# Four graph layers on one core: sums written back into their PSUM banks, the norm's small steps and all attention lows on GpSimd, leaky relu in one pass, and a new order of the units

## The chip, the cores and the metric

The program runs on one core of a Trainium2 chip. The metric is the device time of one execution in microseconds (us). The core's engines are named as in its profile: PE (TensorE, matmuls and transposes; PEld is its weight load), DVE (VectorE), ACT (ScalarE), POOL (GpSimd) and SP (SyncE, which issues the DMAs). Each engine works off its own list of instructions in order, and semaphores hold an instruction until what it needs is done.

## The reference

There are 16 graphs with 512 nodes and 256 features each, and a 512x512 weighted adjacency per graph. Four layers follow each other, each added to its input and normalized over the features:

```
x = _layernorm(x + _L0_gnn_ref(...))   # GCN: relu(adj @ (x W) + b) twice, then adj @ (x W3) + b3
x = _layernorm(x + _L1_gnn_ref(...))   # GAT, one head
x = _layernorm(x + _L2_gnn_ref(...))   # SAGE: relu([x, (adj @ x) / deg] @ W^T)
x = _layernorm(x + _L3_gnn_ref(...))   # 8 heads: tanh(A * (Xc Xp^T)) @ Xp, relu

# GAT
e = leaky_relu(Wh @ a[:256] + swapaxes(Wh @ a[256:], 1, 2), 0.2)
attention = softmax(where(adj > 0.5, e, NEG_INF), axis=1)
out = elu(attention @ Wh)
# layernorm
(x - mean) / sqrt(var + 1e-5)
```

All data is float32.

## The kernel before

**Precision.** Almost every product is made of three passes. A float32 value is split into a high part, a copy as `f32r` (ACT writes it, names with H), and a low part, the value minus the high one (DVE or POOL subtracts, names with L). `product` (L813) then issues high by high, high by low and low by high into one PSUM bank. So nearly every unit of PE work is followed by an ACT copy out of its bank and a subtraction (`low`, L606, on DVE), before the next unit may start.

**Units and stages.** A graph's work is cut into units with short names. Layer 0 (`aT` turns the adjacency, `a0`, `w0`, `s1`, `a1`, `s2`, `a2` are its products, `r` and `h` its relu and high copy), the first norm `n1`; layer 1 (`d` the two score columns with a scratch tile `el`, `dg` and `bc` broadcast them over the rows, `z` the leaky relu, `m` masks it and takes the maximum, `e` exp, `p` the high part of the exponentials, `pL` their low part, `wv` the values scaled by 1/sum, `at` the product, `y` its split, `hp` the product with W, `er`, `ex` and DVE's `er`, `at` the elu and the residual sum), the norm `n2`; layer 2 (`zT` turns x, `G` and `A` multiply by the two halves of W, `ag` is adj times G, DVE's `u` scales it by 1/deg and adds A, DVE's `ag` applies relu and adds x), the norm `n3`; layer 3 (`vT`, `Xp`, `Xc`, `Xn` transposes, `S0` to `S7` scores, each multiplied by the adjacency on DVE and put through tanh on ACT in two halves, `PV0` to `PV7`, `T`), the norm `n4`, and the store.

**Who sets the order.** Each engine has a list in `ORDER`, written out. An entry such as `2.S3` is unit `S3` of the graph two ahead of the turn. `walk` goes through the list once per turn, so that up to five graphs are in work at once, and one turn finishes one graph. `BANK` says which PSUM bank a PE unit writes and which reads of other units must be over first (`free`). Only the eight PSUM banks, and one copy of nearly every SBUF tile, tie the stages to each other beyond the data itself.

**A norm.** For two of the four row tiles at a time, DVE's `moments` takes `bn_stats` and `bn_aggr` (L611, L615), adds epsilon to the variance (`veps`, L618) and negates the mean (`nmean`, L619). POOL's `norm` raises `veps` to the power -0.5 (L343), and applies both to the two tiles (L347).

**Leaky relu.** ACT writes `E = relu(0.8 * bank + w2col)` (L482) from the bank of `bc`, and `wh1 = 0.2 * bank` (L467). POOL adds `wh1` to each of the four mask tiles (L380, units `z0` to `z3`), and DVE adds the mask tile to `E` and takes the maximum (L674).

**Lows of the attention.** POOL makes `pL1` and `pL3` (L384), DVE makes `pL0` and `pL2` (L606).

Of the kernel before, what the change touches and what calls it, by code (L numbers as in the profile page):

```python
# [32 lines left out]
    """,
    "vector": """
        3.m3 4.g0.0 4.g0.1 3.rs 3.pL0 3.rdeg 2.vT0 2.vT1 3.pL2 3.wv0 3.wv1 2.Xl0 4.h0.0 4.h0.1 2.Xl1 3.y0 2.Xc0
        4.s1.0 2.S0.0 2.S0.1 4.s1.1 2.S1.0 2.S1.1 3.y1 4.h1.0 2.S2.0 2.S2.1 2.Xc1 4.h1.1 3.er0 2.S3.0 2.S3.1
        3.at0 4.s2.0 4.s2.1 2.S4.0 2.S4.1 3.n2.0 3.er1 2.S5.0 2.S5.1 3.at1 3.n2.1 2.S6.0 2.S6.1 4.a2.0 4.n1.0
        4.a2.1 2.S7.0 2.S7.1 4.n1.1 3.zT0 3.zT1 2.T0 4.d0 2.T1 3.G0 2.n4.0 3.G1 4.d1 4.dg 2.n4.1 3.u0 3.ag0
        3.n3.0 4.m0 5.aT0 5.aT1 5.aT2 5.aT3 4.m1 3.u1 3.ag1 3.n3.1 4.m2
# [965 lines left out]
```

## Time and profile before

| | before |
|---|---|
| median of 3 runs | 1375.19 us (1373.68 to 1377.18) |
| profiled execution: its own time, its span | 1376.97 us, 1375.2 us |
| PE busy | 1213.4 us, 88% |
| DVE busy | 1081.7 us, 79% |
| ACT busy | 849.9 us, 62% |
| POOL busy | 788.5 us, 57% |
| mean granted TensorE clock | 0.967 of full speed |

Busy time of PE counts the modelled ends of pipelined matmuls, so it hides small gaps. What limits a program of this kind is read from the waits of the engine that has the most work in one turn. A turn is found in the trace as the distance between two executions of the same unit for neighbouring graphs. The span is the 16 turns with those that fill and empty the pipeline.

### The profile page before, as it was taken

The page shows a single profiled execution, that of the slowest core. Times are in us where ns is not written, and L with a number is a line of the kernel's source. Part 1 is how long each engine was busy: PE and PEld are TensorE (multiplying, and loading weights), DVE is VectorE, ACT ScalarE, POOL GpSimd, SP SyncE. Part 2 cuts the span into 40 slices and gives each one's busy share as a digit, 9 for nine tenths or more (in the row PEclk, how much of TensorE's full clock was granted, in tenths as well). Part 3 has the DMA queues.
Part 4 walks back from the last instruction along what each step waited for, and adds up shares of the span by engine and source line. Part 5 has one row for each costly group of instructions (what it writes and reads, how often), then busy time and mean ns, then how long its engine had stood idle before and what let it go on. Part 6 is the DMA issues. An engine that isn't in the chain of part 4 may idle for free.

```text
span 1375.2 us, 23302 instructions
## 1 busy us (share of the span) xinstructions
PE 1213.4 (88%) x8470; PEld 921.8 (67%) x8470; DVE 1081.7 (79%) x2228; ACT 849.9 (62%) x1425; POOL 788.5 (57%) x729
## 2 busy tenths in 40 slices
...
DMA packets 30769, 37.05 MB, mean 27 GB/s; under 512 B 4672, under 2 KB 22208, under 8 KB 30656
## 3 DMA queue, kind: packets, MB, share of 16 engines
...
## 4 chain that ended last, share of the span: by engine, by line
PE 43%; DVE 26%; POOL 19%; issue 9%; ACT 1%; DMA 1%; POOLq 0%; DVEq 0%; SPq 0%
PE PS L813 31%; DVE attn L757 7%; POOL mask L380 6%; POOL x L347 6%; PE PS L955 6%; DVE stats L611 4%; POOL rstd L343 4%; PE PS L968 3%; POOL sL L357 2%; DVE el L662 2%; DVE zL L606 2%; PE PS L830 2%; DVE mv L615 1%; DVE x L763 1%; DVE x L640 1%
## 5 line engine op out<-in xcount | busy, mean ns | idle before, releaser
L757 DVE TENSOR_TENSOR attn<-PS,adjF 128x1024 f32<-128x1024 f32 x256 | 301.0, 1217 | 55.1 <-PE PS L955 55.0
L546 ACT ACTIVATE attn<-attn 128x1024 f32<-128x1024 f32 x256 | 267.0, 1054 | 94.4 <-DVE attn L757 88.5
L369 POOL TENSOR_TENSOR mask<-adjH,adjL 128x512 f32<-128x512 f32 x64 | 84.9, 1336 | 204.5 <-PE PS L813 201.9
L391 POOL TENSOR_TENSOR adjF<-adjH,adjL 128x512 f32<-128x512 f32 x64 | 86.7, 1364 | 193.4 <-DVE attn L757 192.1
L347 POOL TENSOR_SCALAR x<-x,nmean,rstd 128x256 f32<-128x256 f32 x256 | 180.8, 716 | 13.4
L343 POOL TENSOR_TENSOR rstd<-veps,mhalf 128x2 f32<-128x2 f32 x128 | 97.5, 762 | 126.2 <-DVE nmean L619 123.1
L968 PE MATMUL PS<-attn,A 128*32 128x512 f32 x1024 | 137.4, 609 | 4.2 <-ACT pvR L552 2.1
L374 POOL TENSOR_SCALAR mask<-mask 128x512 f32<-128x512 f32 x64 | 125.2, 1957 | 5.7
L813 PE MATMUL PS<-adjH,sH 128*128 128x512 f32 x256 | 106.1, 415 | 15.9 <-DVE adjL L606 14.4
L813 PE MATMUL PS<-adjL,sH 128*128 128x512 f32 x256 | 101.6, 397 | 0.0
L813 PE MATMUL PS<-adjH,sL 128*128 128x512 f32 x256 | 101.3, 396 | 0.0
L611 DVE BATCH_NORM_STATS2 stats<-x 128x6 f32<-128x256 f32 x256 | 95.7, 415 | 2.3
L380 POOL TENSOR_TENSOR mask<-mask,wh 128x512 f32<-128x512 f32 x64 | 94.1, 1496 | 5.1 <-ACT wh L467 5.1
L813 PE MATMUL PS<-gH,adjH 128*128 128x256 f32 x256 | 80.0, 312 | 17.4 <-DVE gL L606 17.4
L830 PE MATMUL PS<-ident,x 128*128 128x128 f32 x256 | 43.3, 309 | 58.9 <-POOL x L347 52.0
L955 PEld LDWEIGHTS PS<-XcH,XpH 32*128 32x128 f32 x512 | 24.7, 182 | 102.1 <-issue 58.5
L606 DVE TENSOR_TENSOR xTL<-hid,xTH 128x512 fp32r<-128x512 f32 x64 | 44.4, 714 | 51.7 <-ACT xTH L458 51.7
L813 PE MATMUL PS<-wH,xTH 128*128 128x256 f32 x256 | 77.2, 302 | 7.2 <-DVE xTL L606 7.2
L830 PEld LDWEIGHTS PS<-ident,x 128*128 128x128 f32 x256 | 31.4, 156 | 75.4 <-POOL x L347 59.0
L813 PE MATMUL PS<-sgH,zH 128*128 128x256 f32 x256 | 76.3, 298 | 5.0 <-DVE zL L606 4.9
L813 PE MATMUL PS<-sH,adjH 128*128 128x256 f32 x256 | 75.4, 295 | 1.6 <-DVE sL L606 1.5
L955 PE MATMUL PS<-XcH,XpH 32*128 32x512 f32 x512 | 64.9, 496 | 12.1 <-DVE attn L757 11.1
...
## 6 DMA issues: line engine op xcount, KB each, us to landing
...
raw<-in_L_gnn_C SPq DMA_DIRECT2D x8, 4.0 KB, 1.7
```

Of the source, the lines that this page charges most:

```text
L343: pool.tensor_tensor(rstd[i][:, half], veps[i][:, half], mhalf[:, half], ALU.pow)\
L347: last = pool.tensor_scalar(dst[:, t, :], src[:, t, :], nmean[i][:, t:t + 1], rstd[i][:, t:t + 1], ALU.add, ALU.mult)
L374: pool.tensor_scalar(mask[:, m, :], mask[:, m, :], 0.5, NEG_INF, ALU.is_le, ALU.mult)\
L380: pool.tensor_tensor(mask[:, t, :], mask[:, t, :], wh1[:], ALU.add).then_inc(pool_z.sem, 1)
L391: pool.tensor_tensor(adjF[:, m, :], f32(adjH[p][:, m, :]), f32(adjL[p][:, m, :]), ALU.add)\
L546: act.activation(a[:], a[:], ACT.Tanh).then_inc(act_S.sem, 1)
L611: last = dve.bn_stats(stats[i][:, t, :], rows[:, t, :])
L757: dve.tensor_tensor(attn[(2 * i + j) % 4][:], PS[:, first:first + 2, :], adjF[:, m:m + 1, :].broadcast_to([P, 2, N]), ALU.mult).then_inc(d ...
L813: last = pe.matmul(dst, a, c, start=(i == 0), stop=(i == n - 1))
L830: last = pe.transpose(bank(unit)[:, n * P:(n + 1) * P], tile(src, n, k), ident[:])
L955: last = pe.matmul(PS[:, first + r, :], a[rows, g, m * P:(m + 1) * P], c[rows, g, :], start=(c is XcH and a is XpH), stop=(a is XpL))
L968: last = pe.matmul(bank(f"PV{g}")[r * DH:(r + 1) * DH, :], XpN[:, m, f0:f0 + DH], attn[(2 * i + r // 2) % 4][:, r % 2, :], start=(m == 0), ...
```

## The change

What is computed stays the same.

- ACT's relu of layer 0 writes back into the bank that it reads, and the high copy and DVE's low read the bank. The tile `hid` is gone.
- DVE's elu sum and SAGE sum (`er`, `u`) write back into the bank, and the next step reads it there.
- The high part of `Xp` is taken by ACT from the bank with the bias, no longer from the SBUF copy, and its low part by DVE from the bank with the bias.
- `veps` and `nmean` move from DVE to POOL, for each half norm: two instructions of 128x2 each, and POOL waits for the first before it raises to the power, and for the second before it applies.
- The leaky relu becomes one ACT instruction (Prelu). `wh1`, its ACT copy and POOL's four `z` are gone, and the weights row for it is no longer scaled by 0.8.
- All four `pL` are POOL's. PE's `at` waits for the fourth.
- `ORDER` and `BANK` are written anew. Both programs have one ACT table load, at the start. The list of DMAs on SP has the same sequence in both.

```diff
-        hid = nc.alloc_sbuf_tensor_at("hid", [P, K, N], fp32, offset=x_at)
-        wh1 = sb("wh1", [P, N])
@@ norm, on POOL
-                pool.wait_ge(dve_ve[i].sem, dve_ve[i].at(b, q))
+                pool.wait_ge(dve_mv[i].sem, dve_mv[i].at(b, q))
+                pool.tensor_scalar(veps[i][:, half], mv[i][:, half, 1], LN_EPS, None, ALU.add).then_inc(pool_veps[i].sem, 1)
+                pool.tensor_scalar(nmean[i][:, half], mv[i][:, half, 0], -1.0, None, ALU.mult).then_inc(pool_nmean[i].sem, 1)
+                pool.wait_ge(pool_veps[i].sem, pool_veps[i].at(b, q))
                 pool.tensor_tensor(rstd[i][:, half], veps[i][:, half], mhalf[:, half], ALU.pow)\
                     .then_inc(pool_rstd[i].sem, 1)
+                pool.wait_ge(pool_nmean[i].sem, pool_nmean[i].at(b, q))
@@ step, on POOL
-                elif name[0] == "z":
-                    t = int(name[1])
-                    pool.wait_ge(act_wb.sem, act_wb.at(b, 0))
-                    pool.wait_ge(pool_mask.sem, pool_mask.at(b, t))
-                    pool.tensor_tensor(mask[:, t, :], mask[:, t, :], wh1[:], ALU.add).then_inc(pool_z.sem, 1)
@@ step, on ACT
-                    act.activation(hid[:, h, :], bank(("w0.", "a1.")[int(l)] + name[3]), ACT.Relu,
+                    hidden = bank(("w0.", "a1.")[int(l)] + name[3])
+                    act.activation(hidden, hidden, ACT.Relu,
                                    bias=(bias1, bias2)[int(l)][:, h:h + 1]).then_inc(act_r[l].sem, 1)
-                elif name == "wb":
-                    act.wait_ge(pe_bc.sem, pe_bc.at(b, 0))
-                    act.activation(wh1[:], bank("bc"), ACT.Copy, scale=ALPHA).then_inc(act_wb.sem, 1)
-                    act.activation(E[:, t, :], bank("bc"), ACT.Relu, scale=1.0 - ALPHA, bias=w2col[:, t:t + 1])\
+                    act.activation(E[:, t, :], bank("bc"), ACT.Prelu, bias=w2col[:, t:t + 1], alpha=ALPHA)\
                         .then_inc(act_z.sem, 1)
-                    act.activation(XpH[:, g, :], XpF[:, g, :], ACT.Copy).then_inc(act_Xh.sem, 1)
+                    act.activation(XpH[:, g, :], bank(f"Xp{g}"), ACT.Identity, bias=biasp[:, g:g + 1]).then_inc(act_Xh.sem, 1)
@@ moments, on DVE
-                dve.wait_ge(dve_mv[i].sem, dve_mv[i].at(b, q))
-                dve.tensor_scalar(veps[i][:, half], mv[i][:, half, 1], LN_EPS, None, ALU.add)
-                dve.tensor_scalar(nmean[i][:, half], mv[i][:, half, 0], -1.0, None, ALU.mult).then_inc(dve_ve[i].sem, 1)
@@ step, on DVE
-                    low(xTL[:, h, :], hid[:, h, :], xTH[:, h, :], act_h[l], dve_h[l], b, h)
+                    low(xTL[:, h, :], bank(("w0.", "a1.")[int(l)] + name[3]), xTH[:, h, :], act_h[l], dve_h[l], b, h)
-                    dve.wait_ge(pool_z.sem, pool_z.at(b, t))
+                    dve.wait_ge(pool_mask.sem, pool_mask.at(b, t))
-                elif name[:2] == "pL":
-                    t = int(name[2])
-                    low(pL[:, t, :], E[:, t, :], pH[:, t, :], act_p, dve_pL, b, t)
-                    dve.scalar_tensor_tensor(out=el[:, q, :], in0=bank(f"hp{q}"), scalar=0.0, in1=el[:, q, :],
+                    dve.scalar_tensor_tensor(out=bank(f"hp{q}"), in0=bank(f"hp{q}"), scalar=0.0, in1=el[:, q, :],
-                    dve.scalar_tensor_tensor(out=rows, in0=A[:, 2 * q:2 * q + 2, :], scalar=0.0, in1=rows,
+                    dve.scalar_tensor_tensor(out=rows, in0=flat(bank(f"ag{q}")), scalar=0.0, in1=rows,
@@ step, on PE
-                    pe.wait_ge(dve_pL.sem, dve_pL.at(b, 1))
-                    pe.wait_ge(pool_pL.sem, pool_pL.at(b, 1))
+                    pe.wait_ge(pool_pL.sem, pool_pL.at(b, 3))
@@ ORDER, the end of PE's turn
-        ... 3.zT0 2.PV6 5.aT0 3.zT1 2.T0 2.PV7 3.G0 2.T1 3.G1 3.A0 3.ag0 4.bc 3.ag1 5.aT1
+        ... 2.S7 3.G0 3.G1 2.PV6 2.PV7 3.A0 2.T1 5.aT0 5.aT1 3.ag0 3.ag1 5.aT2 5.aT3 3.A1 4.bc 5.a0.0 5.a0.1 3.vT0 3.vT1 5.w0.0
```

The first place is POOL, from the second norm of one graph to the lows of the attention. In the names, L369 with L374 are the mask, L391 or L386 the adjacency in float32, L343 or L342 the power, L347 the norm's last step, L357 the low part of x, L380 the units `z`, L384 or L379 the units `pL`, L363 the bias. Before:

```order
L347 TENSOR_SCALAR x<-x,nmean,rstd 128x256 x2
L357 TENSOR_TENSOR sL<-x,sH 128x512 x2
L380 TENSOR_TENSOR mask<-mask,wh 128x512
L343 TENSOR_TENSOR rstd<-veps,mhalf 128x2
L347 TENSOR_SCALAR x<-x,nmean,rstd 128x256 x2
L380 TENSOR_TENSOR mask<-mask,wh 128x512 x3
L343 TENSOR_TENSOR rstd<-veps,mhalf 128x2
L347 TENSOR_SCALAR x<-x,nmean,rstd 128x256 x2
L343 TENSOR_TENSOR rstd<-veps,mhalf 128x2
L347 TENSOR_SCALAR x<-x,nmean,rstd 128x256 x2
L384 TENSOR_TENSOR pL<-E,pH 128x512
L363 TENSOR_TENSOR x<-x,bias 128x1024
```

The same stretch in the changed kernel:

```order
L347 TENSOR_SCALAR x<-x,nmean,rstd 128x256 x2
L357 TENSOR_TENSOR sL<-x,sH 128x512 x2
L374 TENSOR_SCALAR mask<-mask 128x512
L339 TENSOR_SCALAR veps<-mv 128x2
L340 TENSOR_SCALAR nmean<-mv 128x2
L342 TENSOR_TENSOR rstd<-veps,mhalf 128x2
L347 TENSOR_SCALAR x<-x,nmean,rstd 128x256 x2
L339 TENSOR_SCALAR veps<-mv 128x2
L340 TENSOR_SCALAR nmean<-mv 128x2
L342 TENSOR_TENSOR rstd<-veps,mhalf 128x2
L347 TENSOR_SCALAR x<-x,nmean,rstd 128x256 x2
L379 TENSOR_TENSOR pL<-E,pH 128x512 x4
```

The four `z` are gone from between the norms, the two half norms `n4` now both stand ahead of the low parts of x, one mask step is left there, and the two half norms `n3` follow each other ahead of four `pL`.

The second place is PE, from layer 2's product with the adjacency (`gH,adjH`) to the transposes of x for layer 3 (`ident,x`). L889 or L876 is `bc`, the products of `adj` and `s` are `a0`. Before:

```order
L813 MATMUL PS<-gH,adjL 128x256
L889 MATMUL PS<-el,ones 128x512
L813 MATMUL PS<-gH,adjH 128x256
...
L830 MATMUL PS<-ident,adjN 128x128 x12
L813 MATMUL PS<-sgH,zH 128x256
...
L813 MATMUL PS<-adjH,sH 128x512
...
L830 MATMUL PS<-ident,x 128x128 x8
```

In the changed kernel:

```order
L817 MATMUL PS<-ident,adjN 128x128 x8
L800 MATMUL PS<-gH,adjH 128x256
...
L817 MATMUL PS<-ident,adjN 128x128 x8
L800 MATMUL PS<-sgH,zH 128x256
...
L876 MATMUL PS<-el,ones 128x512
L800 MATMUL PS<-adjH,sH 128x512
...
L817 MATMUL PS<-ident,x 128x128 x8
```

`bc` moved from the middle of layer 2's product to behind its last unit `A1`, directly ahead of `a0`, and eight of the adjacency's transposes moved ahead of layer 2's product.

The third place is DVE, between the adjacency's lows (`adjL`) and the low of `a0` (`xTL`). L674 or L662 are the units `m` (with ISA `nmax` their accumulator), L727, L734 or L712, L719 the units `u` and `ag`. Before:

```order
L674 ISA E,nmax<-E,mask 128x512
L674 ISA nmax 128x1
L606 TENSOR_TENSOR adjL<-PS,adjH 128x512 x4
L674 ISA E,nmax<-E,mask 128x512
L674 ISA nmax 128x1
L727 SCALAR_TENSOR_TENSOR A<-PS,rdeg,A 128x256 x2
L734 SCALAR_TENSOR_TENSOR x<-A,x 128x512
L611 BN_STATS stats<-x 128x6 x2
L615 BN_AGGR mv<-stats 128x2 x2
L618 TENSOR_SCALAR veps<-mv 128x2
L619 TENSOR_SCALAR nmean<-mv 128x2
L674 ISA E,nmax<-E,mask 128x512
```

In the changed kernel:

```order
L598 TENSOR_TENSOR adjL<-PS,adjH 128x512 x4
L712 SCALAR_TENSOR_TENSOR PS<-PS,rdeg,A 128x256 x2
L662 ISA E,nmax<-E,mask 128x512
L662 ISA nmax 128x1
...
L719 SCALAR_TENSOR_TENSOR x<-PS,x 128x512
L662 ISA E,nmax<-E,mask 128x512
L662 ISA nmax 128x1
L602 BN_STATS stats<-x 128x6 x2
L606 BN_AGGR mv<-stats 128x2 x2
L598 TENSOR_TENSOR xTL<-PS,xTH 128x512
```

`m0` is no longer ahead of the adjacency's lows, the second SAGE sum `u1` follows them directly, and three `m` stand between it and the end of the third norm's moments, where one stood after the lows before.

## Rows read from the trace of the kernel before

**Rows 1.** The page's span, and busy time, share and instructions of each engine.
```profile
span 1375.2 us, 23302 instructions
PE 1213.4 (88%) x8470; PEld 921.8 (67%) x8470; DVE 1081.7 (79%) x2228; ACT 849.9 (62%) x1425; POOL 788.5 (57%) x729
```

**Rows 2.** Waits of PE over the span: waited for, total us, times, longest.
```profile
PE PS L830 <- POOL x L347: 52.0, 18, 9.5
PE PS L813 <- DVE gL L606: 17.4, 15, 1.2
PE PS L813 <- DVE adjL L606: 14.4, 16, 3.7
```

**Rows 3.** Timeline of PE: first matmul of w0 for the fourth and the sixteenth graph.
```profile
227.05 0.78 PE L813 MATMUL PS<-xTH,wH 128*128 128x512 f32 x1
1180.20 0.48 PE L813 MATMUL PS<-xTH,wH 128*128 128x512 f32 x1
```

**Rows 4.** Timeline of PE in one turn: start, duration, [idle before <- releaser].
```profile
604.47 0.39 PE L813 MATMUL PS<-gH,adjH 128*128 128x256 f32 x1 [1.21 <-DVE gL L606]
607.44 1.02 PE L889 MATMUL PS<-el,ones 128*128 128x512 f32 x2
614.68 0.47 PE L813 MATMUL PS<-adjH,sH 128*128 128x512 f32 x1 [0.61 <-DVE adjL L606]
623.11 1.09 PE L830 MATMUL PS<-ident,x 128*128 128x128 f32 x8 [2.72 <-POOL x L347]
623.95 0.48 PE L813 MATMUL PS<-xTH,wH 128*128 128x512 f32 x1
631.11 0.39 PE L813 MATMUL PS<-pH,wvH 128*128 128x512 f32 x1
```

**Rows 5.** Busy time of PE, PEld, DVE, ACT, POOL in one stretch, then PEclk.
```profile
624.00:632.00 8.00, 8.00 (x30) 6.43 (x29) 5.39 (x7) 5.56 (x12) 4.22 (x3) 0.79 0.01 3
```

**Rows 6.** Timeline of POOL in the same turn, up to PE's wait.
```profile
599.13 1.98 POOL L374 TENSOR_SCALAR mask<-mask 128x512 f32<-128x512 f32 x1
604.72 2.30 POOL L347 TENSOR_SCALAR x<-x,nmean,rstd 128x256 f32<-128x256 f32 x2
612.00 1.10 POOL L347 TENSOR_SCALAR x<-x,nmean,rstd 128x256 f32<-128x256 f32 x2
613.06 4.24 POOL L380 TENSOR_TENSOR mask<-mask,wh 128x512 f32<-128x512 f32 x3
620.63 0.69 POOL L343 TENSOR_TENSOR rstd<-veps,mhalf 128x2 f32<-128x2 f32 x1
621.42 1.62 POOL L347 TENSOR_SCALAR x<-x,nmean,rstd 128x256 f32<-128x256 f32 x2
```

**Rows 7.** Timeline of DVE in the same turn.
```profile
600.69 0.68 DVE L763 TENSOR_TENSOR x<-PS,x 128x512 f32<-128x512 f32 x1
602.94 0.81 DVE L618 TENSOR_SCALAR veps<-mv 128x2 f32<-128x2 f32 x1
603.74 0.68 DVE L606 TENSOR_TENSOR gL<-PS,gH 128x512 fp32r<-128x512 f32 x1
614.49 1.65 DVE L674 CUSTOM_DVE_ANT_0 E<-E,mask 128x512 f32<-128x512 f32 x1
619.03 0.16 DVE L619 TENSOR_SCALAR nmean<-mv 128x2 f32<-128x2 f32 x1
619.10 0.69 DVE L674 CUSTOM_DVE_ANT_0 E<-E,mask 128x512 f32<-128x512 f32 x1
```

**Rows 8.** Groups by line and shape: xcount | busy us, mean ns of one.
```profile
L757 DVE TENSOR_TENSOR attn<-PS,adjF 128x1024 f32<-128x1024 f32 x256 | 301.0, 1217 | 55.1 <-PE PS L955 55.0
L618 DVE TENSOR_SCALAR veps<-mv 128x2 f32<-128x2 f32 x128 | 44.1, 345 | 4.4
L606 DVE TENSOR_TENSOR pL<-E,pH 128x512 fp32r<-128x512 f32 x32 | 32.8, 1025 | 0.0
L384 POOL TENSOR_TENSOR pL<-E,pH 128x512 fp32r<-128x512 f32 x32 | 44.6, 1394 | 16.9 <-ACT pH L500 15.8
```

More of the change, by code:

```diff
@@ L36 @@
[L36 to L39, printed above, removed]
+        1.Xc0 2.rdeg 3.s1.0 1.S0.0 1.S0.1 3.s1.1 2.y1 1.S1.0 1.S1.1 3.h1.0 2.er0 2.at0 1.S2.0 1.S2.1 2.n2.0
@@ L40 @@
+        3.h1.1 2.er1 1.Xc1 1.S3.0 2.at1 1.S3.1 2.n2.1 3.s2.0 3.s2.1 1.S4.0 1.S4.1 3.a2.0 1.S5.0 1.S5.1 1.T0
+        2.zT0 1.S6.0 1.S6.1 3.n1.0 2.zT1 3.a2.1 1.S7.0 1.S7.1 3.n1.1 3.d0 2.G0 2.G1 1.T1 1.n4.0 3.d1 1.n4.1 2.u0
+        2.ag0 3.dg 2.n3.0 4.aT0 4.aT1 4.aT2 4.aT3 2.u1 3.m0 3.m1 2.ag1 3.m2 2.n3.1 4.g0.0 3.m3 4.g0.1 3.rs 2.vT0
+        2.vT1 3.wv0 3.wv1 2.Xl0 4.h0.0 4.h0.1 2.Xl1 3.y0
     """,
     "tensor": """
-        4.aT2 4.aT3 2.A1 4.a0.0 4.a0.1 2.vT0 2.vT1 4.w0.0 4.w0.1 2.Xp0 2.Xp1 3.at0 2.Xc0 2.Xn0 4.s1.0 2.Xn1
```

139 lines of the change are left out of this document (73 added, 66 removed), and 9 rows, old and new, of the table BANK.

## The prediction

> **What bounds the kernel now.** I read the page first: PE is busy 88% of the span, DVE 79%, ACT 62%, POOL 57% [rows 1]. Then the waits of PE, then PE's timeline over one turn, and last POOL and DVE ahead of PE's longest wait. A turn lasts (1180.20 - 227.05) / 12 = 79.4 us [rows 3]. Within it PE waits in three places that matter [rows 4]: 2.72 us at `vT`, the transposes of x for layer 3, until POOL has applied the third norm; 1.21 us at `ag0`, until DVE has the low of `G1`; 0.61 us at `a0`, until DVE has the low of `aT3`. The totals repeat this: 52.0, 17.4 and 14.4 us [rows 2]. Smaller waits behind `zT` and `T` bring the turn's sum to about 5.4 us. Behind the wait at `vT` the granted clock of 624 to 632 us is 0.79, a part of it at 1.2 instead of 2.4 GHz [rows 5], and that stretch takes 1.6 us more than in turns where it is not so. About five turns of twelve show it, 0.6 us per turn on average. So PE's own work is 79.4 - 5.4 - 0.6 = 73.4 us per turn. PE is the bound, and the change can give back at most about 6 us per turn, unless a wait takes their place.
>
> The wait at `vT` belongs to a chain over two engines. DVE ends the moments of `n3.1` at 619.19 [rows 7], but POOL starts the power only at 620.63 [rows 6], since it had the `z` units (4.24 us for three) and the first half of the norm before it. Ahead of that DVE has worked without a gap since `T1` at 600.69.
>
> **The change part by part, in one turn.** I put the start of PE's `at0` at 0 and the next at 73.4 if nothing waits.
>
> *DVE.* The small steps leave: eight `veps` of 0.345 us on average [rows 8] and eight `nmean` of about 0.16 us [rows 7], some 4 us of queue. One of them took 0.81 us [rows 7], five times the shortest, while POOL was at work on x. The two `pL` of 1.025 us [rows 8] leave too. In all 6.1 us of DVE's 67.6 busy (1081.7 / 16). The lows read PSUM instead of SBUF: a low from PSUM took 0.68 us [rows 7], a low from two SBUF tiles 1.03 [rows 8]. I take nothing for this where DVE is not late.
>
> *ACT.* One copy of 128x512 less, Prelu in the place of Relu from the same bank. The program has one table load in both versions, so no reloading. ACT is 62% busy, and I count nothing. No row shows Prelu; at worst it costs what a second pass did, a copy per tile, which is where it was.
>
> *POOL.* It loses four `z` (4.24 / 3 = 1.4 us each, 5.7 in all) and gains two `pL` of 1.39 us and sixteen steps of 128x2. What one of those, x, costs, no row shows. Above it is a tensor_scalar of 128x256, 1.10 / 2 = 0.55 us [rows 6], below it nothing, or the 0.16 us of the same step on DVE. I take x = 0.2, nearer to the lower end, because the 128x256 step has 128 times as many elements; the power at 0.69 us is another operation. POOL then has -5.7 + 2.8 + 3.2 = about as much as before, 49 us of 73 to 79, and no bound by its sum. The Trainium skill, in GPSIMD Engine Reference, section Engine selection, has elementwise work with two inputs about twice as slow on GpSimd as on VectorE, which speaks against moving `pL`. The rows show 1.39 against 1.03 us; by the page `pL` would be about 2.05 us each and POOL's turn 1.3 us longer, which changes nothing as long as POOL's order has gaps.
>
> *The order.* `ag0` gets two `PV`, `A0`, `T1` and two transposes between it and `G1`, about 5 us in place of 1.6, so its 1.21 us go. `aT3`'s low and the third norm stay on one chain, and this I count out.
>
> PE's work from `ag0` to the next `at0` is 631.11 - 604.47 = 26.6 us, less waits (0.61, 2.72) and 1.6 for the clock: 21.7 us [rows 4]. Four more transposes of the adjacency now lie in it, 0.4 us. So `T1` ends on PE at 73.4 - 22.1 = 51.3, and DVE starts its `T1` at 51.4. From `T1` to the end of `n3.1` DVE took 619.19 - 600.69 = 18.5 us [rows 7]. Of this the two `gL` now come earlier (2 x 0.6 issued), four pairs of small steps are gone (4 x 0.5), `m2` is added (0.6), and `m1`, which took 1.65 us while POOL added `z`, should take a free one's 0.69. Left: 18.5 - 1.2 - 2.0 + 0.6 - 0.95 = 15.0 us, so the moments of `n3.1` are ready at 66.4. POOL then needs 2x = 0.4, the power with its wait 0.79, and 1.10 to 1.62 for the two tiles [rows 6]: 68.8 to 69.3, plus 0.15 until PE starts. PE would reach `vT` at 73.4 - 6.4 = 67.0 (6.4 is 631.11 - 623.11 less the clock's 1.6). It waits about 2 to 2.5 us in all for this chain, of which some 0.5 already at `a0`, where the four lows of the adjacency are at the middle of the same DVE chain. The turn becomes 69.3 + 0.15 + 6.4 = 75.9 us, with a few tenths for DVE and POOL holding each other up: 76.1. Of the 0.6 us for the clock I keep 0.2, as the waits are shorter: 76.3.
>
> Behind `bc`, which now has only a0, vT, w0 and Xp (12.3 us) between itself and `at0`, ACT has four z, four e, four p, two g0, two vT, four wv, about 11 us, and DVE 1.2 for the last low of wv: 12.5 us. The wait at `vT` covers this. If it did not, `at0` would wait a few tenths.
>
> Saved per turn: 79.4 - 76.3 = 3.1 us. Twelve turns lie between rows 3, and the next one is of the same form: 13 x 3.1 = 40 us. At the end the 9.5 us wait at `vT` [rows 2] has the same chain without new graphs, and loses about 2 us (two small steps, the `z` ahead of it). Filling the pipeline: `bc` comes later and the adjacency's lows sooner, 0 with 5 us to both sides. Sum: 42 us. The profiled execution's own time is 1376.97 (span 1375.2), so 1335; the median of the three runs is 1.8 us below it, so **1333 us**.
>
> Bounds: with x = 0, `ag` from PSUM faster and no mutual holding the turn is 75.1: 79.4 - 75.1 = 4.3, 13 times that and the 2 at the end are 58 us, total 1317. With x = 0.55 (0.7 more on the chain) and 1 us of holding as in `m1`'s row the turn is 77.8, total 1352. With 5 us for the filling: 1312 to 1357.
>
> **The rivals.**
>
> *The waits vanish.* If DVE's chain is as fast as PE's work, turns are 73.4 to 74.5 and 13 x 5.5 + 2 = 73 us go: 1302. For it: DVE loses 6 us per turn. Against it: the same 15.0 us chain that I counted leaves no room, since it needs 13 at most.
>
> *The wait moves.* Each score unit waits until DVE has read the one before in two halves of 1.22 us [rows 8]. Where the new order leaves only one `PV` and small transposes between two of them, as between `S5` and `S6`, DVE's 2.4 us with the handover are as long as PE's work there. A late DVE in this stretch (the first norm's moments and `zT` lie in it) gives back 1 to 2 us per turn: turns of 77.5 to 79, total 1348 to 1368.
>
> *POOL's queue gates, and the kernel is slower.* From DVE's `n4.0` at 53.1 POOL now has four half norms, the lows of x and one mask step in a row: 4 x (1.9 + 2x) + 2.5 + 2.0 [rows 6, 8], 12.1 + 8x. With c for being held by DVE, the turn is 53.1 + 12.1 + 8x + c + 0.15 + 6.4 = 71.8 + 8x + c. At x = 0.2 and c = 2 it is 75.4, just under the chain that I counted. At x = 0.55 and c = 4.8, four pairs at 2.30 instead of 1.10 us [rows 6], it is 81.0, 1.6 more than now, and 13 x 1.6 = 21 us make it 1396. It decides from 8x + c = 7.6 on. The Trainium skill, in SBUF — State Buffer, section Who interferes with whom, lets a GpSimd instruction that reads SBUF block fully behind a VectorE instruction with two SBUF inputs, which is c; the 2.30 us row fits it. Against it: the changed kernel has fewer such DVE instructions.
>
> *No effect.* The gains go to gaps that PE does not feel, as when the a0 and vT waits only change places: 1371 to 1379.
>
> **How the numbers follow.** Forecast 0.60, waits vanish 0.10, wait moves 0.16, POOL's queue 0.08, no effect 0.06. A difference under 0.3%, 4 us, cannot be told from none here. Faster 0.86, same 0.06, slower 0.08. The range 1308 to 1360 holds the forecast, part of the first rival and half of the second; the forecast alone has 1312 to 1357.
>
> **What would show it.** Turns between two `w0` of 75 to 78 us; the wait at `ag0` gone; PE's wait for POOL at `vT` at 1.5 to 2.5 us; POOL's `veps` near 0.2 us; DVE's stretch from `T1` to the end of `n3.1` near 15 us without a gap; `pL` all on POOL at 1.3 to 1.4 us and not waited for. I am wrong if PE waits for DVE in the score stretch, if x is near 0.5, or if `at0` waits for the attention's chain behind the later `bc`.

## The result, and the profile after

The changed kernel took 1298.35 us (median of 4 runs, 1294.18 to 1301.05) against 1376.18 us for the kernel before, measured beside it (4 runs, 1373.68 to 1378.44): ratio 0.943 [0.940, 0.946]. I had forecast 1333 us with a range of 1308 to 1360. The kernel is faster, but by 78 us instead of 42, and lies below the range, at my first rival (the waits vanish, 1302), though by another way than that rival's.

The page of the kernel after, span and engines, answers to [rows 1]:

```profile
span 1298.9 us, 23190 instructions
PE 1193.1 (92%) x8470; PEld 913.9 (70%) x8470; DVE 982.2 (76%) x1940; ACT 830.5 (64%) x1409; POOL 747.9 (58%) x953
```

Its waits, first of PE [rows 2], then POOL's wait for DVE's moments, which now stands at `veps` where it stood at the power before:

```profile
PE PS L817 <- POOL x L347: 33.6, 16, 8.3
PE PS L800 <- DVE adjL L598: 8.1, 15, 1.8
POOL veps L339 <- DVE mv L606: 226.2, 76, 47.0
```

The wait at `ag0` for the low of `G1` is out of the list (17.4 us before), the one at `vT` is down from 52.0 to 33.6 us, the one for `aT3`'s low from 14.4 to 8.1. PE's timeline, with the first matmul of `w0` for the fourth and the sixteenth graph [rows 3], the `at0` of one turn, and then that turn's places as in [rows 4] (`ag0`, `bc`, `a0`, `vT`, `w0`, the next `at0`):

```profile
212.59 0.48 PE L800 MATMUL PS<-xTH,wH 128*128 128x512 f32 x1
1104.99 0.48 PE L800 MATMUL PS<-xTH,wH 128*128 128x512 f32 x1
...
665.53 0.39 PE L800 MATMUL PS<-pH,wvH 128*128 128x512 f32 x1
...
716.75 0.36 PE L800 MATMUL PS<-gH,adjH 128*128 128x256 f32 x1
724.89 1.02 PE L876 MATMUL PS<-el,ones 128*128 128x512 f32 x2
726.35 0.47 PE L800 MATMUL PS<-adjH,sH 128*128 128x512 f32 x1 [0.44 <-DVE adjL L598]
733.26 1.09 PE L817 MATMUL PS<-ident,x 128*128 128x128 f32 x8 [1.19 <-POOL x L347]
734.11 0.48 PE L800 MATMUL PS<-xTH,wH 128*128 128x512 f32 x1
739.67 0.40 PE L800 MATMUL PS<-pH,wvH 128*128 128x512 f32 x1
```

A turn now lasts (1104.99 - 212.59) / 12 = 74.37 us, 5.06 less than the 79.43 before. Two waits are left in it, at `a0` (0.44) and at `vT` (1.19). The fourth `w0` starts 14.5 us earlier than in [rows 3].

DVE from `T1` to the end of the moments of `n3.1`, which answers to [rows 7]:

```profile
716.16 0.69 DVE L750 TENSOR_TENSOR x<-PS,x 128x512 f32<-128x512 f32 x1 [1.12 <-PE PS L962]
721.03 0.69 DVE L719 SCALAR_TENSOR_TENSOR x<-PS,x 128x512 f32<-128x512 f32 x1
...
730.17 0.25 DVE L606 BATCH_NORM_AGGREGATE mv<-stats 128x2 f32<-128x6 f32 x2
```

POOL from `n4.0` to the end of `n3.1` in the same turn, which answers to [rows 6]:

```profile
718.01 0.30 POOL L339 TENSOR_SCALAR veps<-mv 128x2 f32<-128x2 f32 x1 [1.45 <-DVE mv L606]
...
725.95 1.95 POOL L374 TENSOR_SCALAR mask<-mask 128x512 f32<-128x512 f32 x1
...
730.70 0.23 POOL L339 TENSOR_SCALAR veps<-mv 128x2 f32<-128x2 f32 x1
...
732.11 1.10 POOL L347 TENSOR_SCALAR x<-x,nmean,rstd 128x256 f32<-128x256 f32 x2 [0.18 <-POOL rstd L342]
```

POOL works from 718.01 to 733.21 with no wait but the four of 0.18 us before each application: 15.2 us in one row. DVE hands over the moments at 730.42, and POOL ended `n3.0` at 730.61. Two chains tie here, DVE's and POOL's own queue. Groups after (by line and shape: count | busy us, mean ns):

```profile
L339 POOL TENSOR_SCALAR veps<-mv 128x2 f32<-128x2 f32 x128 | 32.5, 254 | 234.4 <-DVE mv L606 226.2 <-DMA out<-x 4.0
L719 DVE SCALAR_TENSOR_TENSOR x<-PS,x 128x512 f32<-128x512 f32 x32 | 22.1, 690 | 0.6
L475 ACT ACTIVATE E<-PS,w2col 128x512 f32<-128x512 f32 x64 | 40.5, 687 | 2.1 <-PE PS L876 1.4
L379 POOL TENSOR_TENSOR pL<-E,pH 128x512 fp32r<-128x512 f32 x64 | 84.1, 1344 | 5.3 <-ACT pH L493 5.3
```

### The profile page after: what moved, and what is told of

The parts are those of the page before. It is cut to its first block, busy times and chain, and to the rows that moved or that the text cites. A ratio compares the mean times of both kernels' runs of the same rounds, so it can differ in the third digit from the quotient of the medians.

```text
span 1298.9 us, 23190 instructions
## 1 busy us (share of the span) xinstructions
PE 1193.1 (92%) x8470; PEld 913.9 (70%) x8470; DVE 982.2 (76%) x1940; ACT 830.5 (64%) x1409; POOL 747.9 (58%) x953
## 4 chain that ended last, share of the span: by engine, by line
PE 70%; POOL 18%; DVE 5%; issue 4%; ACT 1%; DMA 1%; POOLq 0%; SPq 0%; DVEq 0%; ACTq 0%
PE PS L800 47%; PE PS L954 9%; PE PS L941 9%; POOL x L347 6%; POOL rstd L342 4%; PE PS L817 3%; POOL sL L357 3%; POOL mask L374 2%; POOL veps L339 1%; POOL nmean L340 1%; DVE attn L744 1%; PE PS L962 1%; DVE stats L602 1%; PE PS L928 1%; DVE x L750 1%
## 5 line engine op out<-in xcount | busy, mean ns | idle before, releaser
L538 ACT ACTIVATE attn<-attn 128x1024 f32<-128x1024 f32 x256 | 263.6, 1055 | 96.4 <-DVE attn L744 94.9
L369 POOL TENSOR_TENSOR mask<-adjH,adjL 128x512 f32<-128x512 f32 x64 | 82.2, 1298 | 189.6 <-PE PS L800 189.5
L339 POOL TENSOR_SCALAR veps<-mv 128x2 f32<-128x2 f32 x128 | 32.5, 254 | 234.4 <-DVE mv L606 226.2
L347 POOL TENSOR_SCALAR x<-x,nmean,rstd 128x256 f32<-128x256 f32 x256 | 142.4, 564 | 23.8 <-POOL rstd L342 23.8
L598 DVE TENSOR_TENSOR xTL<-PS,xTH 128x512 fp32r<-128x512 f32 x96 | 65.7, 685 | 91.4 <-ACT xTH L454 63.2
L374 POOL TENSOR_SCALAR mask<-mask 128x512 f32<-128x512 f32 x64 | 124.5, 1946 | 5.6
L386 POOL TENSOR_TENSOR adjF<-adjH,adjL 128x512 f32<-128x512 f32 x64 | 82.8, 1294 | 54.4 <-DVE attn L744 54.4
L342 POOL TENSOR_TENSOR rstd<-veps,mhalf 128x2 f32<-128x2 f32 x128 | 96.9, 757 | 0.0
L379 POOL TENSOR_TENSOR pL<-E,pH 128x512 fp32r<-128x512 f32 x64 | 84.1, 1344 | 5.3 <-ACT pH L493 5.3
L449 ACT ACTIVATE PS<-PS,bias 128x512 f32<-128x512 f32 x64 | 42.5, 664 | 67.3 <-PE PS L800 67.3
L941 PE MATMUL PS<-XcH,XpH 32*128 32x512 f32 x512 | 65.5, 501 | 13.9 <-DVE attn L744 12.1
L800 PEld LDWEIGHTS PS<-adjH,sH 128*128 128x128 f32 x256 | 49.1, 192 | 40.4 <-POOL sL L357 19.7
```

What stands on the lines that cost most here:

```text
L342: pool.tensor_tensor(rstd[i][:, half], veps[i][:, half], mhalf[:, half], ALU.pow)\
L347: last = pool.tensor_scalar(dst[:, t, :], src[:, t, :], nmean[i][:, t:t + 1], rstd[i][:, t:t + 1], ALU.add, ALU.mult)
L369: pool.tensor_tensor(mask[:, m, :], f32(adjH[p][:, m, :]), f32(adjL[p][:, m, :]), ALU.add)\
L374: pool.tensor_scalar(mask[:, m, :], mask[:, m, :], 0.5, NEG_INF, ALU.is_le, ALU.mult)\
L379: pool.tensor_tensor(pL[:, t, :], E[:, t, :], f32(pH[:, t, :]), ALU.subtract)\
L386: pool.tensor_tensor(adjF[:, m, :], f32(adjH[p][:, m, :]), f32(adjL[p][:, m, :]), ALU.add)\
```

## The experiments

Each kernel's turn is taken as above, between the fourth and the sixteenth `w0`. Ratios are to the kernel before, measured beside each kernel; its own medians there were 1374.4 to 1376.7 us, so ratios compare better between rows than times do.

| kernel | median us | ratio | turn us |
|---|---|---|---|
| before | 1376.18 | 1 | 79.43 |
| after | 1298.35 | 0.943 [0.940, 0.946] | 74.37 |
| a_smalls_dve | 1296.50 | 0.943 [0.941, 0.944] | 74.78 |
| a_pl_dve | 1296.66 | 0.943 [0.941, 0.945] | 74.36 |
| newcode_oldorder | 1385.15 | 1.008 [1.006, 1.009] | 80.31 |
| oldcode_neworder | 1457.59 | 1.060 [1.059, 1.062] | 85.34 |
| a_two_pass | 1462.86 | 1.063 [1.062, 1.065] | 85.38 |
| a_mask3_early | 1299.01 | 0.944 [0.942, 0.946] | 74.06 |
| a_both | 1302.36 | 0.947 [0.945, 0.948] | 74.61 |
| a_not_inplace | 1326.03 | 0.964 [0.962, 0.965] | 76.39 |
| b_prelu | 1344.42 | 0.977 [0.975, 0.979] | 77.78 |
| old_pl_dve | 1376.80 | 1.000 [0.999, 1.002] | 79.71 |
| best1 | 1300.11 | 0.945 [0.944, 0.947] | 74.01 |
| best2 | 1299.06 | 0.944 [0.943, 0.946] | 74.80 |
| prelu_neworder | 1310.96 | 0.955 [0.951, 0.958] | 75.29 |
| old_pl_smalls_dve | 1361.45 | 0.991 [0.989, 0.993] | 78.95 |
| a_sage_sbuf | 1319.21 | 0.960 [0.958, 0.962] | 76.07 |
| best3 | 1293.03 | 0.941 [0.939, 0.943] | 74.13 |
| after_again | 1298.23 | 0.943 [0.941, 0.944] | 74.36 |
| best4 | 1294.07 | 0.940 [0.939, 0.941] | 74.20 |

The expectations below were met as to the time by a_pl_dve, prelu_neworder, a_sage_sbuf, best3, after_again and best4, and by the rivals of a_smalls_dve and best1. b_prelu came 0.6 us below its range and a_mask3_early 1 us above. newcode_oldorder lies where its rival put it, but not for the rival's reason. oldcode_neworder, a_two_pass, a_both, a_not_inplace, old_pl_dve, old_pl_smalls_dve and best2 were missed.

### Which part of the change did it

Four kernels first: two put one moved part back, two separate the instructions from the order. The first has `veps` and `nmean` on DVE again, all else as after:

```diff
-                pool.tensor_scalar(veps[i][:, half], mv[i][:, half, 1], LN_EPS, None, ALU.add)...
-                pool.tensor_scalar(nmean[i][:, half], mv[i][:, half, 0], -1.0, None, ALU.mult)...
+                dve.tensor_scalar(veps[i][:, half], mv[i][:, half, 1], LN_EPS, None, ALU.add)
+                dve.tensor_scalar(nmean[i][:, half], mv[i][:, half, 0], -1.0, None, ALU.mult)...
```

> The changed kernel with veps and nmean back on DVE, all else as changed. Chain theory: a turn is as long as the chain T1 -> DVE -> moments of n3.1 -> POOL's norm -> vT. Four pairs of small steps come back onto DVE's part (0.25 to 0.5 us a pair, 1.0 to 2.0) and two steps leave POOL's part (0.6), so the turn grows by 0.4 to 1.4 us, total 1305 to 1320. Rival, the small steps were only load that PE does not feel: 1295 to 1303.

The total did not change. The turn is 0.4 us longer, 5 us over twelve, but the fourth `w0` starts at 208.44 instead of 212.59, and from the last `w0` to the last matmul it is 177.9 us against 183.2. What the turns gain by the small steps on POOL, the filling and the emptying pipeline pay back. That POOL's chain lies beside no other work there is my reading; no run shows it.

The second has `pL0` and `pL2` on DVE: `2.pL0 2.pL1 2.pL2 2.pL3` on POOL becomes `2.pL1 2.pL3`, DVE's list gets `3.pL0` before `2.vT0` and `3.pL2` before `3.wv0`.

> The changed kernel with pL0 and pL2 back on DVE, behind the reciprocal and behind vT's lows. Chain theory: they stand behind n3.1 and ahead of wv's lows, off the chain to vT; at0 may be late by a few tenths: 1295 to 1308. Rival, DVE's total load of 2 us per turn counts: 1320 to 1330.

No effect on the turn (74.36), and none on the total that can be told apart: the attention's lows are free on either engine in this order.

The third has all the new instructions, with `ORDER` and `BANK` of before; the fourth is the opposite.

```diff
-        2.mask3 1.n3.0 1.n3.1 2.pL0 2.pL1 2.pL2 2.pL3 ...
+        1.n2.1 2.n1.0 2.n1.1 2.mask3 1.af2 1.af3 0.n4.0 3.xs0 3.xs1 0.n4.1 1.n3.0 1.n3.1 ...
```

> All edits of the instructions, but the order and the banks of before (units that are gone taken out, the two new pL beside POOL's old ones, a bank freed by its last new reader). Chain theory: the z ahead of n3 on POOL and DVE's small steps are gone, so the wait at vT (2.8 us) goes; the waits at ag0, A0 and a0 stay in part: turn 75.5 to 77, total 1325 to 1345. Rival, the new order brings nearly all: above 1360.

> The instructions of before in the new order and with the new banks (wh1's copy ahead of z0, z0 to z2 between n3.0 and n3.1 on POOL, pL0 and pL2 on DVE). Chain theory: small steps 1 to 2 us and the z on POOL ahead of m0, m1, m2, which stand ahead of n3.1, 2 to 3 us more: turn 77 to 79, total 1335 to 1365. Rival, the order alone brings nearly all: below 1315.

Neither part carries the gain: the new instructions alone are 0.8% slower (under 2%, but clear of 1 by the interval), the new order alone 6% slower, both together 5.7% faster. So the value of a part depends on the other parts, and the next kernels ask which.

### The new order needs the leaky relu in one pass

The kernel after, with `wh1`, `z0` to `z3` and the two-pass leaky relu back:

```diff
-        2.mask3 1.n3.0 1.n3.1 2.pL0 2.pL1 2.pL2 2.pL3 ...
+        2.mask3 1.n3.0 2.z0 2.z1 2.z2 1.n3.1 2.z3 2.pL0 2.pL1 2.pL2 2.pL3 ...
-                    act.activation(E[:, t, :], bank("bc"), ACT.Prelu, bias=w2col[:, t:t + 1], alpha=ALPHA)\
+                    act.activation(E[:, t, :], bank("bc"), ACT.Relu, scale=1.0 - ALPHA, bias=w2col[:, t:t + 1])\
```

> The changed kernel with the leaky relu in two passes again (wh1's copy on ACT ahead of z0, the four z on POOL: z0 to z2 between n3.0 and n3.1, z3 behind it). What the run of the old instructions in the new order cost, 10.9 us per turn, is by the chain theory the z alone, since small steps and pL cost 0.4 and 0.0: turn 83 to 85, total 1425 to 1450. Rival, it is the sum of many edits: turn 77 to 80, total 1335 to 1380.

The turn is 85.38 us, 11.0 more, as in the order alone. DVE and POOL of this kernel ahead of `vT`, and PE's wait there:

```profile
652.15 1.63 DVE L672 CUSTOM_DVE_ANT_0 E<-E,mask 128x512 f32<-128x512 f32 x1 [4.80 <-POOL mask L382]
650.72 4.18 POOL L382 TENSOR_TENSOR mask<-mask,wh 128x512 f32<-128x512 f32 x3
657.79 0.23 POOL L341 TENSOR_SCALAR veps<-mv 128x2 f32<-128x2 f32 x1 [2.88 <-DVE mv L616]
660.34 1.97 PE L827 MATMUL PS<-ident,x 128*128 128x128 f32 x8 [7.95 <-POOL x L349]
```

`bc` now stands close ahead of `vT`. So the `z` have to run on POOL just when `n3` is due, DVE's `m0` waits 4.80 us for them, and `m0` to `m2` stand ahead of the moments of `n3.1`. The wait at `vT` is 6.8 of the 11.0 us. The rest lies behind it, from `vT` to the next `at0`: 10.80 us instead of 6.41, of which 1.65 are a wait of `w0` for DVE's `xTL`; the granted clock of 661 to 669 us is 0.60, a part of it at 1.2 GHz, where 733 to 741 us of the kernel after has 1.00. The same edit alone, in the kernel before (`z0` to `z3`, `wb` out, Prelu in, order otherwise as it was):

```diff
-        ... 0.n4.0 3.xs0 3.xs1 2.z0 0.n4.1 2.z1 2.z2 2.z3 1.n3.0 1.n3.1
+        ... 0.n4.0 3.xs0 3.xs1 0.n4.1 1.n3.0 1.n3.1
-                    act.activation(wh1[:], bank("bc"), ACT.Copy, scale=ALPHA).then_inc(act_wb.sem, 1)
-                    act.activation(E[:, t, :], bank("bc"), ACT.Relu, scale=1.0 - ALPHA, bias=w2col[:, t:t + 1])\
+                    act.activation(E[:, t, :], bank("bc"), ACT.Prelu, bias=w2col[:, t:t + 1], alpha=ALPHA)\
```

> The kernel before with the leaky relu in one pass alone (wh1's copy and the four z gone, their places left out), nothing else. By my prediction's chain POOL then starts n3.1 at once, 1.4 us sooner, and m1 is not slowed, 1 us: turn 77 to 78.2, total 1345 to 1362. Theory from the new runs, in the old order the leaky relu is not what PE waits for, since bc stands 15 us ahead of vT there: 0 to 1 us per turn, total 1358 to 1375.

1344.42 us, 30 less than before beside it: the turn loses 1.65 us and the first three gaps between `w0` go from 61.5, 62.6 and 82.0 us to 56.9, 61.0 and 77.8, 10.4 us of filling. PE's wait for POOL at `vT` is gone from the turn, and waits of 0.31 us at `w0` and 1.20 at the next unit, `Xp0`, take part of its place. So Prelu pays without the new order, but the new order not without Prelu. Prelu itself costs nothing: 687 ns in the kernel after, 688 for the relu before. Then the instructions of before with Prelu in the new order:

> The instructions of before with the leaky relu in one pass as the only edit, in the new order with the new banks (small steps and pL0, pL2 on DVE, sums in SBUF). Theory, leaky relu and order belong together and are nearly all of it; the sums in SBUF hold up little, since POOL has no small steps then: turn 74.5 to 76.5, total 1296 to 1320. Rival, the sums in SBUF cost their 2 us per turn here as well: 1322 to 1335.

1310.96 us (1304.74 to 1318.89), 63 less than before beside it. These two edits are some 63 of the 78 us, give or take the 7 us by which its runs differ.

### Sums in the banks, and the small steps on POOL

The kernel after, with `hid`, `el` and `A` as targets of the sums again:

```diff
-                    act.activation(hidden, hidden, ACT.Relu,
+                    act.activation(hid[:, h, :], hidden, ACT.Relu,
-                    dve.scalar_tensor_tensor(out=rows, in0=flat(bank(f"ag{q}")), scalar=0.0, in1=rows,
+                    dve.scalar_tensor_tensor(out=rows, in0=A[:, 2 * q:2 * q + 2, :], scalar=0.0, in1=rows,
```

> The changed kernel with relu, elu and SAGE sums written to SBUF tiles as before (hid, el, A), the lows and sums reading them there. Chain theory: u0, ag0, u1, ag1 are on DVE's row; ag from two SBUF tiles costs 0.2 us more when POOL is at work: 0 to 0.4 us per turn, total 1296 to 1306. Rival, no effect at all: 1294 to 1300.

It costs 28 us. Then only the second pair of lines, with its first half `u`:

> The changed kernel with only the SAGE sum back in the SBUF tile A (relu and elu stay in PSUM). Theory, the 28 us of the run with all three sums in SBUF come from ag0 and ag1 reading two SBUF tiles while POOL does its small steps: 1318 to 1328. Rival, relu's hid or the elu's el: 1296 to 1305.

Some 21 of the 28 us are this one sum; relu and elu have the rest, and no run separates them. The timeline of a_not_inplace at the first `ag` on DVE, then POOL, and PE at `vT`; and its groups of `veps` and `ag`:

```profile
659.35 0.69 DVE L721 SCALAR_TENSOR_TENSOR x<-A,x 128x512 f32<-128x512 f32 x1
659.96 0.69 DVE L639 TENSOR_TENSOR el<-ident,w1col 128x512 f32<-128x512 f32 x1
659.50 0.62 POOL L342 TENSOR_SCALAR nmean<-mv 128x2 f32<-128x2 f32 x1
660.09 1.12 POOL L344 TENSOR_TENSOR rstd<-veps,mhalf 128x2 f32<-128x2 f32 x1
673.12 1.10 PE L819 MATMUL PS<-ident,x 128*128 128x128 f32 x8 [2.34 <-POOL x L349]
```

```profile
L341 POOL TENSOR_SCALAR veps<-mv 128x2 f32<-128x2 f32 x128 | 42.5, 332 | 223.7 <-DVE mv L608 215.4 <-DMA out<-x 4.0
L721 DVE SCALAR_TENSOR_TENSOR x<-A,x 128x512 f32<-128x512 f32 x32 | 22.1, 689 | 0.6
```

The same two steps of POOL in the kernel after, beside its `ag0` at 721.03:

```profile
721.17 0.23 POOL L340 TENSOR_SCALAR nmean<-mv 128x2 f32<-128x2 f32 x1
721.36 0.71 POOL L342 TENSOR_TENSOR rstd<-veps,mhalf 128x2 f32<-128x2 f32 x1
```

While DVE reads two SBUF tiles (`x<-A,x`, then `el<-ident,w1col`), POOL's steps of 0.23 and 0.71 us last 0.62 and 1.12. DVE's own `ag` is as long from `A` (689 ns) as from the bank (690). POOL's row from `n4.0` to the end of `n3.1` is 16.7 us instead of 15.2, and the wait at `vT` 2.34 instead of 1.19. The longer wait has a second price: the stretch from `vT` to `at0` takes 8.0 us instead of 6.4 in five of the twelve turns (596 to 604 us: granted clock 0.79), in the kernel after in one. Together that is 1.2 + 0.5 of the turn's 2.0 us. Where DVE makes the small steps, the sums hardly matter: prelu_neworder has them in SBUF and a turn of 75.29, a_smalls_dve has them in the banks and 74.78 (they differ besides in where `pL0` and `pL2` are made, which a_pl_dve shows to be free). So the 28 us are what the banks are worth beside small steps on POOL. This is the mechanism of my third rival, 8x + c, with its sign turned: reading the bank takes c away. The Trainium skill, in SBUF — State Buffer, section Who interferes with whom, has a VectorE instruction with two SBUF inputs contend with a GpSimd instruction that reads SBUF, and one with a single SBUF input not; the trace agrees (0.62 and 1.12 us against 0.23 and 0.71).

### Why the same edits lose in the old order

New instructions in the old order with `pL0`, `pL2` back on DVE, and then with the small steps back too:

```diff
-        2.pL0 2.pL1 3.xb 2.pL2 2.pL3 3.whole0 ...
+        2.pL1 3.xb 2.pL3 3.whole0 ...
```

> All edits in the order of before, but pL0 and pL2 on DVE and pL1 and pL3 on POOL, as before. In that order with all four pL on POOL at0 waits 1.8 us for the lows of wv. Theory, four pL and the bias in a row on POOL hold up DVE's lows of wv, which have two SBUF inputs: the wait at at0 goes, 1 to 2.5 us per turn, total 1345 to 1368. Rival, ACT's row between vT and wv sets it: 1378 to 1388.

> The order of before with the leaky relu in one pass and the sums in PSUM; small steps and pL0, pL2 on DVE as before. Theory, the small steps on POOL are what cost in the old order, since n4.1, the store of 3 us, n3.0 and n3.1 stand in one row ahead of vT there and four pairs of 0.6 us come into it: total 1338 to 1352. Rival, the sums in PSUM and their banks cost: 1365 to 1378.

With b_prelu this makes a ladder in the old order: Prelu alone 1344, the sums in the banks 1361, the small steps on POOL 1377, all `pL` on POOL 1385. Each step has its row. First PE's wait for the lows of layer 0's hidden rows, in b_prelu and in old_pl_smalls_dve:

```profile
PE PS L804 <- DVE xTL L597: 13.5, 19, 4.0
```

```profile
PE PS L806 <- DVE xTL L596: 26.6, 33, 3.2
```

PE in one turn of old_pl_smalls_dve, at `Xc0`, which does not read `xTL` but writes the bank where the relu stood:

```profile
623.28 0.47 PE L806 MATMUL PS<-XpH,cH 128*128 128x512 f32 x1 [0.99 <-DVE xTL L596]
```

A relu in the bank keeps the bank until its high and low copies are read, and `Xc0` stands too close behind for that in the old order: 13.1 of the 17 us by these rows; no run separates the sums in this order. POOL, PE and DVE of newcode_oldorder show the other two steps:

```profile
612.03 0.23 POOL L339 TENSOR_SCALAR veps<-mv 128x2 f32<-128x2 f32 x1 [3.02 <-DMA out<-x]
617.71 1.09 PE L817 MATMUL PS<-ident,x 128*128 128x128 f32 x8 [2.12 <-POOL x L347]
620.83 5.21 DVE L672 SCALAR_TENSOR_TENSOR wvL<-x,rsum,wvH 128x256 fp32r<-128x256 f32 x4 [0.51 <-ACT wvH L501]
626.10 0.50 PE L800 MATMUL PS<-pH,wvH 128*128 128x512 f32 x1 [1.82 <-DVE wvL L672]
```

The wait of `n3.0` for the store that `n4.1` started is not the cost: old_pl_smalls_dve has it too (3.01 us). But there the power of `n3.1` still waits for DVE:

```profile
608.70 0.99 POOL L341 TENSOR_TENSOR rstd<-veps,mhalf 128x2 f32<-128x2 f32 x1 [1.91 <-DVE nmean L609]
```

The small steps use up this slack. POOL's row then ends last, and PE waits for it at `vT`: 52.4 us in all in old_pl_dve, 45.1 in newcode_oldorder, 11.7 in old_pl_smalls_dve. And `wvL`, with two SBUF inputs, takes 1.3 us each beside POOL's `pL`, so that PE waits 1.82 us at `at0`. With `pL0` and `pL2` on DVE the wait at `at0` is nearly gone, but the total falls by only 8 us, since the waits at `vT` and `Xc0` grow. In the new order PE does not wait at `at0` at all.

### Is the tie the bound, and is there a better version?

If DVE's and POOL's chains tie, shortening one must give nothing. `mask3` moved ahead of `n1.0` (POOL's row 1.95 shorter), then also `m0` to `m2` behind `ag1` and `n3.1` on DVE:

```diff
-        2.mask3 1.n3.0 1.n3.1 ...   2.n2.1 2.af0 3.whole3 2.af1 3.mask2 3.n1.0
+        1.n3.0 1.n3.1 ...           2.n2.1 2.af0 3.whole3 3.mask2 2.af1 3.mask3 3.n1.0
-        2.u1 3.m0 3.m1 2.ag1 3.m2 2.n3.1 4.g0.0        (second kernel, DVE)
+        2.u1 2.ag1 3.m0 2.n3.1 3.m1 3.m2 4.g0.0
```

> The changed kernel with POOL's mask3 taken from ahead of n3.0 to ahead of the first norm, mask2 with it one step sooner, where POOL waits for DVE. Two-chain theory: POOL's row n4.0 to n3.1 and DVE's row T1 to n3.1 end within 0.3 us of each other, so 1.95 us off POOL's alone gives 0.1 to 0.5 us per turn, total 1289 to 1298. Rival, POOL's queue alone sets the turn: 1.2 us per turn, total 1275 to 1285.

> The same, and DVE's m1 and m2 behind the moments of n3.1, so 1.3 us off DVE's row as well. Two-chain theory: the wait at vT (1.2 us) nearly goes, 1.0 to 1.4 us per turn, total 1276 to 1285; what stays is the wait at a0 behind bc (1.0). Rival, the later m make the attention late and at0 waits instead: 1290 to 1300.

best1 adds an ACT list with all `z` first and the high copies of `g0` earlier, and best2 has the small steps on DVE besides:

```diff
-        3.z2 3.e0 3.z3 3.p0 3.e1 4.g0.0 3.e2 3.p1 3.p2 4.g0.1 3.e3
+        3.z2 3.z3 3.e0 4.g0.0 3.p0 3.e1 3.p1 4.g0.1 3.e2 3.p2 3.e3
```

> The changed kernel with mask3 ahead of the first norm on POOL, m1 and m2 behind n3.1's moments on DVE, and ACT's list with all z first, g0.0 ahead of p0 and g0.1 ahead of e2. Two-chain theory: both chains to vT are 1.3 us shorter and w0 no longer waits for g0.1 as it did with the second edit alone: turn 73.0 to 73.6, total 1276 to 1290. Rival, w0 or at0 waits instead: 1292 to 1302.

> The same with the small steps back on DVE. They cost 0.4 us per turn in the full turns and gave back 4 us while the pipeline filled and 5 us at its end: 0 to 5 us below the run without this, total 1272 to 1290. Rival, the end's gain was chance between two executions: 3 to 8 us above it.

Alone next to nothing (turn 74.06, 0.3 less, and no change in the total), as the tie says, but together nothing either (74.61, 74.01, 74.80). POOL of a_mask3_early, then POOL and PE of best1:

```profile
725.00 0.23 POOL L339 TENSOR_SCALAR veps<-mv 128x2 f32<-128x2 f32 x1 [0.53 <-DMA out<-x]
726.40 1.95 POOL L347 TENSOR_SCALAR x<-x,nmean,rstd 128x256 f32<-128x256 f32 x2 [0.18 <-POOL rstd L342]
729.20 0.23 POOL L339 TENSOR_SCALAR veps<-mv 128x2 f32<-128x2 f32 x1 [0.85 <-DVE mv L606]
```

```profile
728.42 0.50 POOL L339 TENSOR_SCALAR veps<-mv 128x2 f32<-128x2 f32 x1 [0.15 <-DVE mv L606]
729.00 0.53 POOL L340 TENSOR_SCALAR nmean<-mv 128x2 f32<-128x2 f32 x1
731.68 1.09 PE L817 MATMUL PS<-ident,x 128*128 128x128 f32 x8 [0.71 <-POOL x L347]
```

Without `mask3` the norm comes up to the store's end, and its `x` takes 1.95 us beside DVE's masking. `n3.1` then waits 0.85 us for DVE's moments, so DVE's chain is the one that ends last now. In best1 the masking moved behind `n3.1` stands beside POOL's small steps and doubles them, and the wait at `vT` falls only from 1.19 to 0.71. In a_both it falls to 0.53, but `w0` waits 0.81 us for DVE's `xTL`, which it did not in the kernel after.

Last, the small steps of the norms 1 and 2 on DVE, 3 and 4 on POOL (best3), the same with `pL0`, `pL2` on DVE (best4), and the kernel after once more beside it:

```diff
+                if i in "12":
+                    pool.wait_ge(dve_ve[i].sem, dve_ve[i].at(b, q))
+                else:
                     pool.wait_ge(dve_mv[i].sem, dve_mv[i].at(b, q))
```

> The changed kernel with the small steps of the first two norms on DVE and those of the third and fourth on POOL. Theory, the first two are not in the row ahead of vT but in the row that counts while the pipeline fills: turn 74.2 to 74.5, filling 3 to 5 us shorter, total 1289 to 1296. Rival, the difference at the filling was chance: 1296 to 1301.

> The changed kernel once more, as the measure for the run beside it: 1294 to 1301.

> The changed kernel with the small steps of the first two norms and pL0 and pL2 on DVE. In the full turns neither cost anything, and each shortened the filling by about 4 us in its own run. Theory, both are real and do not add up fully: 3 to 8 us below the run beside it. Rival, chance at the filling: within 2 us of it.

best3 took 1293.03 us, and best4 1294.07 (1292.67 to 1294.41) beside 1298.23 (1294.31 to 1299.23) for the kernel after: 4 us less than the changed kernel, with intervals that overlap a little (0.9399 [0.9386, 0.9412] and 0.9426 [0.9409, 0.9442]). These two have the lowest medians, but the gain is at the limit of what can be told apart, and not shown.

## Why the prediction was wrong, point by point

The sum was 42 us, in these terms: 12 turns at 3.1, one more turn and 2 us at the end, nothing for the filling. Measured on the spans, 1375.2 - 1298.9 = 76.3: 12 turns at 5.06 are 60.7; the filling gave 14.5; from the last `w0` to the end of the span 1.1. The path that I named (`T1`, DVE's chain, `n3.1`, `vT`) sets the turn, tied with POOL's own queue, which ends 0.2 us later. What was mis-sized, by its terms: 23.5 us more in the turns, 14.5 more in the filling, 4 less at the end, together the 34 us between 42 and 76.

**PE's own work, 73.4.** I took the idle times of [rows 4] off the turn. They count from the modelled end of a pipelined matmul, which is later than the start of the next would be. PE's timeline of the kernel before has, behind its `bc` at 607.44 [rows 4]:

```profile
607.90 0.68 PE L813 MATMUL PS<-gH,adjH 128*128 128x256 f32 x1
```

That unit started 0.46 us after `bc`'s first matmul, without a wait; after, `a0` starts 726.35 - 724.89 = 1.46 us after it: a wait of 1.0 us where the idle column has 0.44. Start to start, `bc` and the last `a0` unit hold 2.2 us of wait in the turn of 74.37, leaving about 72; the turn before held 7.2 to 7.5, not 6.0. So `T1` on DVE starts at 716.16 - 665.53 = 50.6 behind `at0`, not at 51.4.

**DVE's chain, 15.0.** It took 730.42 - 716.16 = 14.3. In the row before, an `ag` took 0.89 us and the next instruction followed 0.93 behind its start; after, 0.69 and 0.61:

```profile
609.16 0.89 DVE L734 SCALAR_TENSOR_TENSOR x<-A,x 128x512 f32<-128x512 f32 x1
```

For the two `ag` this is 0.6 of the 0.7 us. I had set it to nothing in the sum and kept it for the bounds, as an effect of the bank. It is one of the order: a_not_inplace reads `A` and has 689 ns. POOL then took 2.79, within 2.4 to 2.9, and PE 6.41 from `vT` to `at0`, as said. With 0.4 us that I had added for holding and the clock, all this is the 2.0 us between 76.3 and 74.4. Over 12 turns this is 23.5 us (12 x 1.96). Of the clock I had the size right and the count wrong: before, the stretch from `vT` to `at0` took 7.8 to 8.0 us in seven of the twelve turns, not five, and 6.79 in the others, 0.67 us per turn (0.6 taken); after it took 8.01 us in one and 6.41 in the others, 0.13 per turn (0.2 kept).

**The filling, 0 ± 5.** The gap between the third and fourth `w0` is already a full turn, with all its waits: 82.0 us before, 74.2 after. I counted it as filling and gave it nothing. The first two gaps lost another 7.5 us, and b_prelu shows 10.4 of these filling microseconds from one edit. In its first gap the wait of the second graph's `a0` for `adjL` fell from 3.72 to 1.73 us, and `a0` to `w0` took 7.1 us instead of 9.7; that is 4.6 of the 10.4. Which waits gave the first two gaps of the kernel after, I did not settle.

**The end, -5.** 1.1 us. With the small steps on DVE the end from the last `w0` is 6.4 us shorter (187.5 us against 193.9), so they cost there what the rest gave.

**The sums in the banks, 0 in the sum.** 28 us in the run. I priced the reading instruction (DVE not late, nothing gained) and not what it does to the engine beside it, POOL's small steps.

**Right:** the wait at `ag0` goes; x = 0.23 to 0.30 us (0.2 taken); Prelu and the `pL` cost nothing here (1344 ns, not waited for); `at0` does not wait behind the later `bc`; the turn is set by a tie close to the rival "POOL's queue gates". That one had 12.1 + 8x + c; POOL's row of 15.2 gives about 3 for 8x + c, under the 4.3 at which it would pass my chain of 76.1. The 7.6 that I gave is not where it decides the turn but where the turn is as long as before (71.8 + 7.6 = 79.4).

**The rival that matched in time** said that turns of 73.4 to 74.5 need a DVE chain of at most 13 us. The chain is 14.3 and the waits have not vanished. Its number was met because 73.4 was too high and the filling too low.
